# Spreading a pair's extra rows inside the transposed accumulation: eight 128-column products instead of four of 512

**Profiler page.** One profiled execution on the slowest core, in us unless ns is written; L12 is line 12 of the kernel. 1 busy time (PEld: TensorE's weight loads), 2 busy tenths in 40 slices (PEclk: granted clock), 3 DMA queues, 4 the chain that ended last, 5 costly groups with the idle time before them and its releaser, 6 DMA issues.

```text
span 2483.8 us, 30307 instructions
## 1 busy us (share of the span) xinstructions
PE 1735.5 (70%) x9426; PEld 1414.2 (57%) x9426; DVE 1831.9 (74%) x3472; ACT 1497.2 (60%) x3164; POOL 1381.7 (56%) x688
## 2 busy tenths in 40 slices
PE   7999999999999999999999999998400000000000
PEld 6788888888888888888888888886200000000000
DVE  7846777877787777777777777777587777676666
ACT  4343555555555555555555545554499998888877
POOL 5034556556656555555555555556496565665654
PEclk9999999999999999999999999999655555555555
DMA  5467888888988898888898888888999999999998
GB/s 192 146 229 213 257 271 268 270 248 273 275 275 252 269 280 252 273 266 264 259 272 266 273 270 256 260 267 246 373 425 426 426 426 426 426 420 411 418 414 351
DMA packets 125251, 750.32 MB, mean 302 GB/s; under 512 B 20777, under 2 KB 20777, under 8 KB 65694
## 3 DMA queue, kind: packets, MB, share of 16 engines
q1 hardware_dynamic: 71422, 615.82, 66.2%
q0 software_dynamic: 53664, 132.51, 20.9%
HBM read 512.70 MB, written 246.22 MB: 306 GB/s over the span
## 4 chain that ended last, share of the span: by engine, by line
PE 62%; DMA 15%; ACT 12%; DVE 6%; POOL 3%; issue 2%; SPq 0%; DVEq 0%; ACTq 0%; POOLq 0%
PE pd L609 13%; PE pd L607 13%; PE pd L608 13%; DMA out<-hx 5%; ACT hx L992 4%; ACT hx L982 4%; DMA hx<-h_scratch 3%; PE px L712 3%; PE pz L712 3%; PE pz L713 3%; PE pz L714 3%; PE px L713 3%; PE px L714 3%; DMA out<-h_out 2%; DMA h_out<-h_scratch 2%
## 5 line engine op out<-in xcount | busy, mean ns | idle before, releaser
L607 PE MATMUL pd<-wc_hi,x_hi 128*128 128x512 f32 x1564 | 626.4, 400 | 17.8 <-DVE wc_lo L1032 15.2
L843 ACT ACTIVATE h_out<-pd 128x512 f32<-128x512 f32 x391 | 233.7, 598 | 636.7 <-PE pd L609 636.3
L609 PE MATMUL pd<-wc_hi,x_lo 128*128 128x512 f32 x1564 | 613.4, 392 | 0.0
L608 PE MATMUL pd<-wc_lo,x_hi 128*128 128x512 f32 x1564 | 611.5, 391 | 0.0
L1513 POOL DMA_INDIRECT h_scratch<-zz,si x156 | 299.5, 1920 | 451.5 <-ACT zz L890 234.0
L1538 POOL TENSOR_TENSOR hx<-hx,scale_b 128x2560 f32<-128x2560 f32 (+1 forms) x72 | 338.1, 4708 | 192.5 <-DMA hx<-h_scratch 192.5
L607 PEld LDWEIGHTS pd<-wc_hi,x_hi 128*128 128x128 f32 x1564 | 294.6, 188 | 76.3 <-issue 16.2
L609 PEld LDWEIGHTS pd<-wc_hi,x_lo 128*128 128x128 f32 x1564 | 294.4, 188 | 64.0
L608 PEld LDWEIGHTS pd<-wc_lo,x_hi 128*128 128x128 f32 x1564 | 295.3, 189 | 58.0
L1462 POOL DMA_INDIRECT xn<-x,gi x156 | 279.3, 1790 | 47.7 <-issue 43.1
L835 ACT ACTIVATE x_hi<-raw 128x640 fp32r<-128x640 f32 (+1 forms) x316 | 227.4, 724 | 52.2 <-DMA raw<-xT_whole 52.1
(11 more groups left out here) (267 smaller groups left out, 3519.6 us busy)
## 6 DMA issues: line engine op xcount, KB each, us to landing
raw<-xT_whole SPq DMA_DIRECT2D x78, 1280.0 KB, 7.8
h_scratch<-h_out SPq DMA_DIRECT2D x78, 1280.0 KB, 11.3
hx<-x SPq DMA_DIRECT2D x78, 1280.0 KB, 20.7
hs<-h_scratch SPq DMA_DIRECT2D x76, 1280.0 KB, 7.3
hx<-h_scratch SPq DMA_DIRECT2D x59, 1280.0 KB, 15.4
out<-hx SPq DMA_DIRECT2D x59, 1280.0 KB, 18.1
h_out<-h_scratch SPq DMA_DIRECT2D x18, 1280.0 KB, 15.4
out<-h_out SPq DMA_DIRECT2D x18, 1280.0 KB, 18.6
```

The lines of the kernel that those rows point to most:

```text
L607: pe.matmul(pd[i][0:n, :], hi, wc["hi"][:, kc, :], start=kc == 0, stop=False)
L608: pe.matmul(pd[i][0:n, :], hi, wc["lo"][:, kc, :], start=False, stop=False)
L609: last = pe.matmul(pd[i][0:n, :], lo, wc["hi"][:, kc, :], start=False, stop=kc == KC - 1)
L843: act.activation(h_out[0:n, b, t, :], pd[(b + t) % 2][0:n, :], ACT.Copy).then_inc(s_ev, 1)
```

**Starting point.**

- median of 3 runs: 2482.01 us (2481.43 to 2484.95)
- profiled execution, its own time: 2485.49 us
- its span: 2483.8 us
- TensorE busy: 1735.5 us (70%), 9426 products
- TensorE weight loads: 1414.2 us (57%)
- VectorE busy: 1831.9 us (74%)
- ScalarE busy: 1497.2 us (60%)
- GpSimd busy: 1381.7 us (56%)
- DMA: 750.32 MB, 302 GB/s

**Task.**

```python
summed = segment_sum(x[src], dst, num_segments=n)
cnt = segment_sum(ones, dst, num_segments=n)
aggr = summed / maximum(cnt, 1.0)[:, None]
h = aggr @ W_l.T + b_l + x @ W_r.T
mu = mean(h, axis=0); var = mean(square(h - mu), axis=0)
h_norm = (h - mu) * rsqrt(var + eps) * gamma + beta
x = layernorm(x + relu(h_norm), axis=-1)
```

**Patch.** The list of extras of a pair (up to 128) becomes two lists of up to 64, one for each half. The high parts of half 0's list lie in partitions 0 to 63 and its low parts in 64 to 127; half 1 has them the other way round (tile `xs`). Differences are transposed as they come from the gathers (xf), without the extras, by transposes that leave the bank open, and the extras are added in the bank by products whose stationary operand is a 128x128 chunk of xs and whose moving operand is 128 columns of `spread`. The sum in dd and its tile are gone. dT_hi and dT_lo are cut by chunk pairs of both halves rather than by half. In the preparation, extras are marked and ranked for the two halves separately.

```diff
 # TensorE, per pair
-            def spread_extras(u, h):
-                ...
-                to = spread[:, h * P:(h + 1) * P]
-                pe.matmul(spread_to[h][:], to, xe_hi[:], start=True, stop=False)
-                pe.matmul(spread_to[h][:], to, xe_lo[:], start=False, stop=True).then_inc(s_e, 1)
-            def transpose_difference(u, h):
-                ...
-                for kc in range(KC):
-                    last = pe.transpose(turned[h][:, kc * P:(kc + 1) * P], dd[:, h, kc * P:(kc + 1) * P], ident[:])
-                last.then_inc(s_x, 1)
+            def transpose_differences(u):
+                pe.wait_ge(s_t, 2 * u + 2)
+                if u > 0:
+                    pe.wait_ge(s_dl, 2 * u)
+                for kc in range(KC):
+                    for h in range(2):
+                        at = kc % 2 * PW + h * P
+                        pe.matmul(turned[kc // 2][:, at:at + P], xf[:, u % 2, h, kc * P:(kc + 1) * P], ident[:],
+                                  is_transpose=True, start=at == 0, stop=False)
+                pe.wait_ge(s_xel, 2 * u + 2)
+                pe.wait_ge(s_spread, u + 1)
+                for m in range(2):
+                    for kc in (2 * m, 2 * m + 1):
+                        for h in range(2):
+                            at = kc % 2 * PW + h * P
+                            last = pe.matmul(turned[m][:, at:at + P], xs[:, h, kc * P:(kc + 1) * P],
+                                             spread[:, h * P:(h + 1) * P], start=False, stop=at == PW + P)
+                    last.then_inc(s_x, 1)
 # order of a turn
-                        spread_extras(a, 0)
                     plain(0)
                     if a is not None:
-                        spread_extras(a, 1)
+                        transpose_differences(a)
                     plain(1)
-                        transpose_difference(a, 0)
                     plain(2)
-                        transpose_difference(a, 1)
                     plain(3)
 # ScalarE
-                act.activation(xe_hi[:], xe[:], ACT.Copy).then_inc(s_xeh, 1)
+                for h in range(2):
+                    act.activation(xs[list_of(h), h, :], xe[list_of(h), :], ACT.Copy).then_inc(s_xeh, 1)
-                act.activation(dT_hi[h][:]..., turned[h][:], ACT.Copy).then_inc(s_dh, 1)
+                act.activation(dT_hi[:, 2 * m:2 * m + 2, :]..., turned[m][:], ACT.Copy).then_inc(s_dh, 1)
 # VectorE
             def extras_low(u):
-                dve.wait_ge(s_xeh, u + 1)
-                dve.tensor_tensor(xe_lo[:], xe[:], xe_hi[:].bitcast(F32), ALU.subtract).then_inc(s_xel, 1)
                 if u > 0:
-                    dve.wait_ge(s_e, 2 * u)
-                dve.tensor_scalar(spread[:], iota1_f[:], ct[:, u % 4, 17:18], None, ALU.is_equal).then_inc(s_spread, 1)
-            def difference(u, h):
-                ...
-                dve.tensor_tensor(dd[:, h, :], spread_to[h][:], xf[:, u % 2, h, :], ALU.add).then_inc(s_d, 1)
+                    dve.wait_ge(s_x, 2 * u)
+                for h in range(2):
+                    dve.wait_ge(s_xeh, 2 * u + h + 1)
+                    dve.tensor_tensor(xs[list_of(1 - h), h, :], xe[list_of(h), :], xs[list_of(h), h, :].bitcast(F32),
+                                      ALU.subtract).then_inc(s_xel, 1)
+                for h in range(2):
+                    cols = slice(h * P, (h + 1) * P)
+                    for to in range(2):
+                        last = dve.tensor_scalar(spread[list_of(to), cols], iota1_f[list_of(h), cols],
+                                                 ct[list_of(h), u % 4, 17:18], None, ALU.is_equal)
+                last.then_inc(s_spread, 1)
 # preparation: member, sofar and their ranking products once for each half
-            link(dve.tensor_tensor(b2["sofar"][a, w], b2["sofar"][a, w - 1], b2["member"][a, w - 1], ALU.add))
+            dve.tensor_tensor(b2["sofar0"][a, w], b2["sofar0"][a, w - 1], b2["member0"][a, w - 1], ALU.add)
+            link(dve.tensor_tensor(b2["sofar1"][a, w], b2["sofar1"][a, w - 1], b2["member1"][a, w - 1], ALU.add))
```

More of the change, by code:

```diff
@@ L36 @@
 HELD = 4
+XL = P // 2
 EMPTY = 1 << 16
@@ L174, in bass_sage_batchnorm_residual_layernorm_kernel @@
         e2 = {n: s0(f"e2_{n}", [P, WIN, U], F32) for n in ("a", "b", "c", "d", "srel", "act", "loop")}
-        b2 = {n: s0(f"b2_{n}", [P, WIN, U], BF16) for n in ("slot", "member", "sofar")}
+        b2 = {n: s0(f"b2_{n}", [P, WIN, U], BF16) for n in ("slot", "member0", "member1", "sofar0")}
+        b2["sofar1"] = got[:, 6].rearrange("p w u -> p (w u)").bitcast(BF16)[:, 0:WIN * U].rearrange("p (w u) -> p w u", w=WIN)
         seen = got[:, 1:3].rearrange("p a w u -> p (a w) u")[:, 0:HOTS]
@@ L182, in bass_sage_batchnorm_residual_layernorm_kernel @@
         hs = sr("hs", [P, 2, TG, D], F32)
-        dT_hi = [sr(f"dT_hi{h}", [P, KC, P], F32R) for h in range(2)]
-        dT_lo = [sr(f"dT_lo{h}", [P, KC, P], F32R) for h in range(2)]
+        dT_hi = sr("dT_hi", [P, KC, PW], F32R)
+        dT_lo = sr("dT_lo", [P, KC, PW], F32R)
         z_sum = sr("z_sum", [P, 2, D], F32)
@@ L210, in bass_sage_batchnorm_residual_layernorm_kernel @@
         xe = sr("xe", [P, D], F32)
-        xe_hi = sr("xe_hi", [P, D], F32R)
-        xe_lo = sr("xe_lo", [P, D], F32R)
-        dd = sr("dd", [P, 2, D], F32)
+        xs = sr("xs", [P, 2, D], F32R)
         zz = sr("zz", [P, 2, 2, D], F32)
@@ L241, in bass_sage_batchnorm_residual_layernorm_kernel @@
         banks = [(pe_, px), (pz, psl), (p6, p7)]
-        spread_to, turned = (pe_, p6), (px, p7)
-        z_to = (pz, px)
+        turned = (px, p7)
+        z_to = (pz, p6)
         turn = [pe_, px, pz, psl, *pd]
@@ L274, in bass_sage_batchnorm_residual_layernorm_kernel @@
             "differences_begun", "extras_hi", "extras_lo", "spread_ready"))
-        s_e, s_d, s_x, s_dh, s_dl, s_z, s_ze = (sem(n) for n in (
-            "extras_spread", "differences_ready", "differences_transposed", "dT_hi_ready", "dT_lo_ready",
-            "z_summed", "z_copied"))
+        s_x, s_dh, s_dl, s_z, s_ze = (sem(n) for n in (
+            "differences_transposed", "dT_hi_ready", "dT_lo_ready", "z_summed", "z_copied"))
         s_sc = [[sem(f"z_added{h}_{b}") for b in range(2)] for h in range(2)]
@@ L307, in lo_by_dve, with list_of @@
             return KC * g - KC * MIDDLE + KC + 1
+        def list_of(h):
+            return slice(h * XL, (h + 1) * XL)
         def turns():
@@ L652, in rank_extras @@
                 pe.wait_ge(s_member, 1)
[L653 to L656, removed]
+                for h in range(2):
+                    for j in range(2):
+                        pe.matmul(banks[1 + h][j][0:EB, 0:HALF], tri[0:EB, 0:EB], half(b2[f"member{h}"], j),
+                                  start=True, stop=False)
+                        last = pe.matmul(banks[1 + h][j][0:EB, 0:HALF], ones_b[0:EB, 0:EB], half(b2[f"sofar{h}"], j),
+                                         start=False, stop=True)
                 last.then_inc(s_xrank, 1)
@@ L687, in fill_slots @@
                 last.then_inc(s_slot, 1)
-            def spread_extras(u, h):
-                if h == 0:
-                    pe.wait_ge(s_xel, u + 1)
-                    pe.wait_ge(s_spread, u + 1)
+            def transpose_differences(u):
+                pe.wait_ge(s_t, 2 * u + 2)
                 if u > 0:
-                    pe.wait_ge(s_d, 2 * u + h - 1)
-                to = spread[:, h * P:(h + 1) * P]
-                pe.matmul(spread_to[h][:], to, xe_hi[:], start=True, stop=False)
-                pe.matmul(spread_to[h][:], to, xe_lo[:], start=False, stop=True).then_inc(s_e, 1)
@@ L699, in transpose_difference @@
-            def transpose_difference(u, h):
[L700 to L704, removed]
-                for kc in range(KC):
-                    last = pe.transpose(turned[h][:, kc * P:(kc + 1) * P], dd[:, h, kc * P:(kc + 1) * P], ident[:])
-                last.then_inc(s_x, 1)
-            def times_wl(out_bank, n, h=0):
+                    pe.wait_ge(s_dl, 2 * u)
@@ L710, in times_wl @@
+            def times_wl(out_bank, n, h=0, lows=None):
                 for kc in range(KC):
-                    hi, lo = dT_hi[h][:, kc, 0:n], dT_lo[h][:, kc, 0:n]
+                    if kc == 2 and lows is not None:
+                        pe.wait_ge(s_dl, lows)
+                    hi, lo = dT_hi[:, kc, h * P:h * P + n], dT_lo[:, kc, h * P:h * P + n]
                     pe.matmul(out_bank[0:n, :], hi, wl["hi"][:, kc, :], start=kc == 0, stop=False)
@@ L719, in correction @@
                     pe.wait_ge(s_wll, KC)
[L720 to L723, removed]
+                pe.wait_ge(s_dl, 2 * u + 1 + h)
+                if u > 0:
+                    pe.wait_ge(s_ze, 2 * u - 1 + h)
+                times_wl(z_to[h], P, h, 2 * u + 2).then_inc(s_z, 1)
             def sum_columns(m, acc, tiles):
@@ L774, in plain @@
                             product(g, g % 2, t)
```

(90 more changed lines are left out.)

**Outcome.** Change in run time: +0.51%.

The changed kernel takes 2498.45 us (median of 5 runs, 2493.06 to 2501.11) against 2482.01 us: the medians are 16.4 us apart. The ratio of the runs is 1.0051, 95% interval 1.0036 to 1.0066, which is 12.7 us, so the kernel is slower by a little over half a per cent. The forecast was 59 us slower, about four times that loss. The profiled execution took 2501.11 us with a span of 2499.4 us, 15.6 us longer than the span before; what follows divides those 15.6 us.

What follows compares the result with a forecast made beforehand. TensorE was taken as the bound; per pair 1.76 us added for narrow products, less 0.91 for four removed wide products and 0.1 for grouping, gave +0.75 us, times 78 = +59 us, to 2541 us, range 2456 to 2556.

Steps and rivals of the forecast that it cites:

- TensorE bounds the kernel where the change acts: Where the change acts, TensorE is busy 399.46 of 400 us, so its time per pair is counted and multiplied by 78.
- Eight narrow products cost 0.22 us each, 1.76 us a pair: TensorE, per pair: eight added one-pass products of 128 columns, own weight loads, 0.19 to 0.23 us each, 1.76 us together.
- The fast way: TensorE: narrow products at 0.09 us, eight cost 0.70, pair saves 0.31 us, 2458 us; chance of over 0.2% faster 0.35.
- Grouping the transposes saves 0.1 us a pair: TensorE, per pair: all eight transposes in one place save one seam with the following product, about 0.1 us.
- New waits in the turn would be covered: In the turn: new waits expected to be covered, as the extras are needed one plain tile later; no cost counted.
- What VectorE and ScalarE lose is off the path: VectorE's split copies and saved sums into dd are off the path; VectorE has 93 us to spare, ScalarE 188.
- The longer preparation costs 1 us: In the preparation: four more ranking products and some VectorE steps cost about 1 us.

**Why the direction was right, and the size and the reason wrong.**

The cause of the loss: TensorE was full before the change, and in 20 of 78 turns VectorE's work for the next pair was ready at most 1.4 us ahead of it, in four of them not ahead at all. The change lengthened this work, put one more step of it, the sums over the gathered rows, in front of TensorE, and left less room for it. In the turns in which a load of x starts the chain, the work between the landing of x and TensorE's first product for the next pair grew by 3.2 us, and TensorE came to that product only 1.8 us later after the issue of the load. A load of over 7.8 us now stalls TensorE, where it was 9.2 us before; the loads took 7.4 to 10.6 us in the two kernels. TensorE stalled ahead of the transposes, 12.8 us in 8 recorded waits, 9.2 us of them in five such turns. Three of the stalls, of 2.2 to 2.4 us, were followed by products at half rate. In all, eleven turns became 17.7 us longer.

With the first step for the extras moved ahead of ScalarE's wait for x, the kernel took 2481.87 us (0.9985 of before); with the 0/1 matrix, 1.2 us of work, moved ahead of VectorE's wait, 2485.50 us (0.9998); with the transposes one tile later, 2484.92 us (1.0001), against 2498.45 us for the change as it was. Three different ways to relieve the same chain each take away the whole loss.

Point by point:

- *TensorE bounds the kernel where the change acts.* Right: it was busy 399.46 of 400 us, and its idle time in the same stretch after the change is 4.1 us.
- *Eight narrow products cost 0.22 us each, 1.76 us a pair: between 0.19 us, with the weight load of 188 ns exposed, and 0.23 us, the price of 512 columns.* Wrong by a factor of two, below both bounds, and this made the size: doubling them lengthened undisturbed turns by 0.89 us, 0.11 us each. With that price the forecast's own sum is 0.89 - 0.91 - 0.1 = -0.12 us a pair, 9 us faster in all; the trace's undisturbed turns are 0.04 us shorter, 78 x 0.04 = 3 us faster, instead of 59 us slower. The step was to take a recorded length of a load for the distance between loads. The trace of the kernel before had the evidence against it: transposes of the same shape, with loads recorded at 140 ns, took 0.44 us for four, 0.11 us each. The Trainium skill, "TensorE: Matmul & The Clock Gate", section "LDWEIGHTS (loading the stationary operand)", gives columns / 1.2 in ns for a load; an estimate from it for 128 columns is 107 ns. The 0.11 us of both kinds agree with it, the recorded 140 and 192 ns do not.
- *The fast way, in which the narrow products go at the transposes' 0.09 us, and 2458 us.* The comparison was right and the figure was not. It divided the 0.35 us from the first of four transposes to the next product by four, but that product then held the engine 0.09 us longer than usual. The transposes take 0.11 us each, and so do the narrow products.
- *Grouping the transposes saves 0.1 us a pair.* Too much: transposes and products together went from 1.79 to 1.77 us, and undisturbed turns by 0.04 us.
- *New waits in the turn would be covered, since the extras are wanted one plain tile later.* This step failed, and it is where the measured loss lies. The extras did move later, but the transposes now read the sums directly, and TensorE's first need of a pair became the last thing that VectorE makes for it. The tile is worth 2.7 us, yet against the load of x TensorE asks only 1.8 us later, as the load too is issued 1.0 us later in the turn. The chain from the cut of x to what TensorE waits for grew from 3.1 to 6.3 us. The two turns that stalled for 2.2 us took 24.37 and 22.87 us instead of 18.84.
- *What VectorE and ScalarE lose is off the path, since VectorE has 93 of 400 us to spare.* Wrong in the same way: the share is an average. An operation on 64 of 128 partitions takes as long as one on all (0.686 against 0.690 us for 512 columns), so cutting one into two doubles it. With nothing but this splitting put into the kernel before, the kernel took 2505.47 us (1.0075), 14.7 us of the increase between the first and the last pair. "VectorE: DVE Perf Modes" of the Trainium skill, section "Why `tensor_reduce` can't reduce along partition axis", has each of the 128 lanes as a pipeline of its own that streams along the free dimension. These rows agree.
- *The longer preparation costs 1 us.* Not contradicted: the first pair's correction starts 1.8 us later, and 0.0 to 2.1 us later in the three kernels with the same preparation that lost nothing.

The direction was right for a reason that the prediction did not give, so it was luck. Had the price been taken right and the waits still called covered, it would have said faster. What is left open: how long the load of x takes differs from turn to turn and from one execution to the next, and no run shows why, so the share of each turn is not fixed. Two of the eight stalls, 1.2 us together, follow late gathers and not x. And why the sums placed ahead of the extras' low parts cost 69 us more than the change as it was (2567.73 us) is read from its trace, not tried apart.

**What to carry to other kernels.**

When an engine is full, look up for each thing that it reads how long before it the thing was ready, turn by turn and not on average: here it was at most 1.4 us in 20 of 78 turns, and adding 2 us of work on engines with a quarter or more of their time free cost half a per cent. Where the work starts with a transfer, count from the issue of the transfer: moving work on the full engine can move that issue too. If a change makes the full engine read a value directly that another engine used to take first, the value's place in the maker's order must move too, but a step that waits for a transfer must not be moved ahead of one that is ready. Price a narrow product by the distance between starts of its nearest relatives, taken inside a row of them, not by the recorded length of its load.

**What the runs showed of the hardware.**

- One-pass products of 128 columns, each with its own load of 128 columns, start 0.11 us apart, as float32 transposes of the same shape do (0.44 and 0.43 us for four), against 0.23 us for 512 columns: a quarter of the columns costs half the time. The loads are recorded with 192 and 140 ns.
- Two stalls of 2.2 us of TensorE were followed by products 0.43 us apart (granted clock 0.63 over 4.6 us behind one of them, 0.50 over 5 us behind the other), and their turns grew by 4.0 and 5.5 us; one of 2.4 us in the last pair was followed by the same; stalls of 0.9 to 1.8 us in other turns had no such aftermath, and their turns grew by 1.1 to 2.7 us. With the sums placed ahead of the low parts, though, a stall of 1.6 us that came 3 us behind one of 1.5 us was followed by a granted clock of 0.50, so the length of one stall alone did not decide it.
- Comparisons of 64 partitions x 128 columns took 284 ns each, four of them 1.2 us, where one of 128 x 256 took 348 ns.
